# Channel-mix stage: the router's products turned round, VectorE put in TensorE's order, one normalisation on ScalarE, the time-mix output added to h by a DMA

## The chip, the cores and the metric

One core of one Trainium2 chip. TensorE (PE, with its weight load PEld), VectorE (DVE), ScalarE (ACT) and GpSimd (POOL) each run their own instruction stream in order; SyncE (SP) issues DMAs. The engines wait for one another by semaphores. The metric is the device time of one execution in microseconds.

## The reference

A block of four sequences of 1024 rows with 512 features. A modulated layer norm gives h. Then time-mix, channel-mix, and a mixture of eight experts; here only what the change touches:

```python
x = x + jnp.einsum('btc,dc->btd', r * wkv, tm_Wout)       # x is h; this is "o" (time-mix output)
h2 = _layernorm(x, ln2_g, ln2_b)
xr2 = cm_mu_r * h2 + (1.0 - cm_mu_r) * _shift(h2)
xk2 = cm_mu_k * h2 + (1.0 - cm_mu_k) * _shift(h2)
r2 = jax.nn.sigmoid(jnp.einsum('btc,dc->btd', xr2, cm_Wr))
k2 = jnp.square(jax.nn.relu(jnp.einsum('btc,dc->btd', xk2, cm_Wk)))
x = x + r2 * jnp.einsum('btc,dc->btd', k2, cm_Wv)
...
x = x + ga * (the above);  h = _layernorm(x) * (1 + cb) + sb      # "h3"
logits = jnp.einsum('bsd,ed->bse', h, Wr)                  # the router, 8 experts
```

## The kernel before

The rows are handled in 32 tiles of 128. The kernel runs stage after stage: time-mix (to about 464 us), channel-mix with the router (to about 909 us), shared and then routed experts, and the combination. Every fp32 product is made of three products with operands split in a high and a low part (`product`, L418 and on: lines L424, L425, L426), twelve matmuls of 512 columns for a 128x512x512 product. Rows are turned by four 128x128 transposes (L435).

Within a stage each engine has a list of steps with lags (`sweep`, L91, and `in_turn`, L104): in iteration t the engine does each step in the order of the list, for tile t minus the lag. The order of the list is thus the order of the engine's instructions, written by hand. A helper `Steps` counts a semaphore up step by step; `done(n, name)` is the count at which that step of tile n is over.

The channel-mix stage, for one tile:

- SP loads h and o from HBM (`load_ho`, L585), GpSimd adds them to x2 (`x2`, L784), SP stores x2 (`store_x2`, L601) and loads it again later as x2r (`load_x2`, L625).
- VectorE takes statistics and moments (`stats_2`, `moments_2`), GpSimd makes rstd from them (`rstd_2`, two 128x1 operations), VectorE makes xh = (x2 - mean) * rstd (`xhat_2`, L1261).
- TensorE turns xh (`t2`), ScalarE scales it into h2T (`h2T_of`). VectorE sets the first column (`first_col_2`, L1268), GpSimd takes the difference to the shifted row (`diff_2`, L798), VectorE makes eight 128x128 mixes (`mixes_2`, L1274), ScalarE and VectorE split them (`mix2_hi`, `mix_lo_2`).
- TensorE multiplies (`r2`, `k2`); ScalarE makes sr2 and k2; TensorE turns k2 (`tk`), ScalarE and VectorE split it (`k2hi`, `k2lo`), TensorE multiplies by the value weights (`cv`). VectorE makes y (`y_of`, L1296).
- GpSimd does y + x2r, times the gate, plus x (`x3`, `gated`, `xres`, L804 to L822: three 128x512 operations).
- VectorE takes statistics of the result, GpSimd its rstd (`rstd_3`), VectorE makes h3 in two steps (`scaled_3` L1311, `h3_of` L1324), TensorE turns it (`t3`), ScalarE and VectorE split it (`h3hi`, `h3lo`, L1333).
- The router (L1673): for each of four chunks, h3_hi and then h3_lo are the stationary operand and the 16 columns of `wrt_hl` (router weights, high and low part) the moving one, eight matmuls. VectorE adds the two halves of the 16 columns into logits (`logits_out`, L1338, two instructions).

TensorE's list is r2 of tile t, tk of t-1, t3 of t-4, k2 of t, t2 of t+2, the router of t-4, cv of t-1 (L1694).

## Time and profile before

| | us |
|---|---|
| median of three runs (1963.12, 1964.3, 1970.59) | 1964.3 |
| profiled execution, span from first to last instruction | 1967.3 |
| PE busy | 1751.4 (89%) |
| DVE busy | 1323.2 (67%) |
| ACT busy | 716.7 (36%) |
| POOL busy | 575.9 (29%) |

The profiled execution's own time is not shown apart from its span; its time is read as the span, 1967.3 us. The busy shares are means over stages that differ: TensorE is nearly full in the time-mix stage and in the expert stages, which the change leaves alone but for one store in time-mix. What the change is worth is to be read in the channel-mix stage, in the waits of its engines and in the timeline of one tile. The page's row of the granted TensorE clock shows full speed as 9 and falls to 8 in the slices of that stage.

### The profile page before, as it was taken

What the parts mean: (1) busy time and instruction counts of PE and PEld (TensorE: products, weight loads), DVE (VectorE), ACT (ScalarE), POOL (GpSimd) and SP (SyncE); (2) the same over time, 40 slices, a digit from 0 to 9 for tenths busy, and PEclk for the clock granted to TensorE, in tenths of its full rate; (3) what the DMA queues carried; (4) which work ended last, traced back from release to release, by engine and by line L of the source; (5) the groups of instructions that cost most, each with busy time, mean ns of one, the idle gap of its engine ahead of it and who ended that gap; (6) DMA issues with size and microseconds to landing.
All of it is one profiled execution on the core that took longest, in us unless ns stands there. A gap on an engine that the chain in (4) does not pass through costs nothing.

```text
span 1967.3 us, 29963 instructions
## 1 busy us (share of the span) xinstructions
PE 1751.4 (89%) x9188; PEld 1523.2 (77%) x9188; DVE 1323.2 (67%) x2361; ACT 716.7 (36%) x1146; POOL 575.9 (29%) x691
## 2 busy tenths in 40 slices
PE   4599999997899999997999999999999999999800
PEld 0488888885777777776899999998999999999800
DVE  4899999965898898877432333326666666666566
ACT  2344444443433343333111111115554554554322
POOL 0343333323776676643144410000000000000076
PEclk8799999998998888887999999999999999999955
DMA  8333333327544334322455521105667767667387
GB/s 322 115 122 116 116 116 116 116 84 255 199 145 149 133 134 144 128 89 83 148 181 186 185 92 43 43 22 187 240 231 248 241 230 248 238 232 248 108 260 252
DMA packets 140152, 321.82 MB, mean 164 GB/s; under 512 B 20184, under 2 KB 20184, under 8 KB 134864
## 3 DMA queue, kind: packets, MB, share of 16 engines
q1 hardware_dynamic: 116080, 258.94, 39.4%
q0 software_dynamic: 12800, 41.95, 6.5%
q10 hardware_dynamic: 11232, 20.45, 2.7%
q8 instruction: 18, 0.29, 0.1%
q14 instruction: 22, 0.18, 0.0%
HBM read 213.23 MB, written 108.05 MB: 163 GB/s over the span
## 4 chain that ended last, share of the span: by engine, by line
PE 74%; DVE 14%; POOL 4%; issue 4%; DMA 3%; ACT 1%; SPq 0%; DVEq 0%; POOLq 0%; ACTq 0%
PE bank L424 17%; PE bank L426 17%; PE bank L425 17%; DVE mix L1280 5%; PE bank L1730 5%; PE bank L1728 5%; PE bank L1729 5%; PE bank L435 4%; POOL cb_y L863 3%; PE bank L1722 2%; DVE xh L1265 2%; DVE h_lo L1335 1%; PE bank L1678 1%; DMA stage<-in_w_k 1%; PE bank L1679 1%
## 5 line engine op out<-in xcount | busy, mean ns | idle before, releaser
L424 PE MATMUL bank<-gu_hi,ex_x_hi 128*128 128x352 f32 x1136 | 382.0, 336 | 0.8 <-DVE gu_lo L1362 0.8
L426 PE MATMUL bank<-gu_hi,ex_x_lo 128*128 128x352 f32 x1136 | 369.5, 325 | 0.0
L425 PE MATMUL bank<-gu_lo,ex_x_hi 128*128 128x352 f32 x1136 | 369.2, 325 | 0.0
L863 POOL DMA_INDIRECT cb_y<-expert_out_rows,slots x64 | 69.2, 1081 | 738.9 <-DMA expert_out_rows<-y_rows 719.7
L1478 DVE TENSOR_TENSOR hid<-bank,sg_t 128x352 f32<-128x352 f32 x142 | 74.5, 525 | 307.6 <-ACT sg_t L1015 307.6
L424 PEld LDWEIGHTS bank<-gu_hi,ex_x_hi 128*128 128x128 f32 x1136 | 216.1, 190 | 1.2 <-issue 1.2
L425 PEld LDWEIGHTS bank<-gu_lo,ex_x_hi 128*128 128x128 f32 x1136 | 216.1, 190 | 0.0
L426 PEld LDWEIGHTS bank<-gu_hi,ex_x_lo 128*128 128x128 f32 x1136 | 215.2, 189 | 0.0
L1015 ACT ACTIVATE sg_t<-bank 128x352 f32<-128x352 f32 x142 | 65.8, 464 | 396.6 <-PE bank L426 396.6
L1728 PE MATMUL bank<-dn_hi,hid_hi 128*128 128x512 f32 x426 | 168.0, 394 | 3.1 <-DVE hid_lo L1482 3.1
L1730 PE MATMUL bank<-dn_hi,hid_lo 128*128 128x512 f32 x426 | 168.2, 395 | 0.0
L1729 PE MATMUL bank<-dn_lo,hid_hi 128*128 128x512 f32 x426 | 166.3, 390 | 0.0
L1356 DVE TENSOR_TENSOR ex_x_lo<-bank,ex_x_hi 128x512 fp32r<-128x512 f32 x110 | 75.7, 688 | 82.7 <-ACT ex_x_hi L968 60.0
L1501 DVE TENSOR_TENSOR gu_lo<-raw,gu_hi 128x2816 fp32r<-128x2816 f32 x39 | 120.2, 3082 | 1.4 <-ACT gu_hi L1034 1.4
L424 PE MATMUL bank<-w_r_hi,xm_hi 128*128 128x512 f32 x256 | 103.8, 405 | 14.4 <-DVE h1T L1208 10.0
L1280 DVE SCALAR_TENSOR_TENSOR mix<-diff,vecs,h2T 128x128 f32<-128x128 f32 x256 | 107.6, 489 | 1.6 <-POOL diff L801 1.6
L424 PE MATMUL bank<-w_k_hi,xm_hi 128*128 128x512 f32 x256 | 105.9, 414 | 0.0
L1034 ACT ACTIVATE gu_hi<-raw 128x2816 fp32r<-128x2816 f32 x39 | 99.8, 2559 | 13.1 <-issue 10.5
L1217 DVE SCALAR_TENSOR_TENSOR stage<-diff,vecs,h1T 128x128 f32<-128x128 f32 x384 | 102.7, 340 | 2.6 <-POOL diff L769 2.6
L425 PE MATMUL bank<-w_r_lo,xm_hi 128*128 128x512 f32 x256 | 102.2, 399 | 0.0
L426 PE MATMUL bank<-w_r_hi,xm_lo 128*128 128x512 f32 x256 | 102.2, 399 | 0.0
L425 PE MATMUL bank<-w_k_lo,xm_hi 128*128 128x512 f32 x256 | 100.6, 393 | 0.0
(214 smaller groups left out, 3999.8 us busy)
## 6 DMA issues: line engine op xcount, KB each, us to landing
raw<-in_ex_gu SPq DMA_DIRECT2D x39, 1408.0 KB, 6.6
expert_in_rows<-zero_rows SPq DMA_DIRECT2D x32, 624.0 KB
raw<-in_ex_dn SPq DMA_DIRECT2D x39, 512.0 KB, 7.5
ex_x<-expert_in_rows SPq DMA_DIRECT2D x78, 256.0 KB, 2.7
expert_out_rows<-y_rows ACTq DMA_DIRECT2D x78, 256.0 KB, 2.0
h_rows<-h_t SPq DMA_DIRECT2D x64, 256.0 KB, 2.6
x_t<-in_x SPq DMA_DIRECT2D x32, 256.0 KB, 2.8
timemix_rows<-o_t SPq DMA_DIRECT2D x32, 256.0 KB, 2.0
```

The lines of the kernel that those rows point to most:

```text
L424: pe.matmul(acc, act_hi[i], w_hi[i], start=(i == 0), stop=False)
L425: pe.matmul(acc, act_hi[i], w_lo[i], start=False, stop=False)
L426: last = pe.matmul(acc, act_lo[i], w_hi[i], start=False, stop=(i == chunks - 1))
L435: last = pe.transpose(bank[:, c * P:(c + 1) * P], rows[:, c * P:(c + 1) * P], ident[:])
L863: pool.indirect_dma_start(rows[:, pair % 2, a, :], None, ys_d, bass.IndirectOffsetOnAxis(ap=slots[:, k, n:n + 1], axis=0)).then_inc(arrive ...
L1034: act.activation(flat_of(gu_hi, t), raw[t.p][:, 0:C * GU], ACT.Copy).then_inc(rw_hi_act.sem, 1)
L1217: last = dve.scalar_tensor_tensor(mix1[:, m, c, :], diff1[:, c, :], vecs[:, mu, c:c + 1], h1T[:, t.p, c, 0:P], ALU.mult, ALU.add)
L1280: last = dve.scalar_tensor_tensor(mix2[:, m, c, :], diff2[:, c, :], vecs[:, mu, c:c + 1], h2T[:, t.p, c, 0:P], ALU.mult, ALU.add)
L1501: dve.tensor_tensor(flat_of(w_lo, t), raw[t.p][:, cols], flat_of(w_hi, t).bitcast(F32), ALU.subtract).then_inc(rw_lo_vec.sem, 1)
L1728: pe.matmul(PS_Y[:], hid_hi[:, c, :], dn_hi[w][:, c, :], start=start and c == 0, stop=False)
L1729: pe.matmul(PS_Y[:], hid_hi[:, c, :], dn_lo[w][:, c, :], start=False, stop=False)
L1730: last = pe.matmul(PS_Y[:], hid_lo[:, c, :], dn_hi[w][:, c, :], start=False, stop=stop and c == FK - 1)
```

## The change

The router is turned round: the router weights, padded to 128 columns, are stationary, and h3's high and low part, now side by side in `h3_hl`, are the 256 moving columns: four matmuls instead of eight. The result has experts along partitions; ScalarE copies it to `lg_t`, and two small fp32 matmuls against `halves` (two 8x8 identities one above the other) bring it back to rows and add the parts. VectorE copies the logits in one instruction. The router's lag goes from 4 to 5 and its place from behind t2 to behind t3. VectorE's list is reordered. xh is made by ScalarE in two passes (less the mean, then times rstd); GpSimd makes the negated mean. x2 is no longer made by GpSimd: its DMA queue adds the time-mix output o to h's rows in HBM (`add_o`, in GpSimd's time-mix list), SP loads x2 from there.

```diff
-            sweep(sp, NT, *in_turn((store_o, 3), (load_x, -5), (store_h, -3), (zero_part, 0), (first_ho, 1), (next_ho, 3)))
+            sweep(sp, NT, *in_turn((load_x, -5), (store_h, -3), (zero_part, 0), (first_x2, 1)))
...
-            sweep(sp, NT, *in_turn((later_ho, -5), (load_mod2, 0), (load_ahead, 1), (load_x2, 1), (store_xres, 2), (load_xr, 1), (store_h3, 3), (later_x2, -4)))
+            sweep(sp, NT, *in_turn((later_x2, -4), (load_mod2, 0), (load_ahead, 1), (load_x2r, 1), (load_xr, 1), (store_xres, 2), (store_h3, 3)))
...
+            def add_o(t):
+                row = pool.snap(t.n * P) if t.pair is not None else t.n * P
+                pool.wait_ge(*o_act.done(t.n, "o"))
+                pool.wait_ge(h_out[t.p], 16 * t.half + 16)
+                pool.tensor_tensor(pool_one[:, t.p:t.p + 1], eps[:], eps[:], ALU.add)
+                pool.dma_start(h_d[bass.ds(row, P), :], o_t[:, t.p, :], accum_op=ALU.add).then_inc(o_out[t.p], 16)
...
-            sweep(pool, NT, *in_turn((diff, -1), (x_rstd, -4), (rw, 1), (h_rstd, -3)))
+            sweep(pool, NT, *in_turn((diff, -1), (x_rstd, -4), (add_o, 3), (rw, 1), (h_rstd, -3)))
...
-                pool.tensor_tensor(x2_t[:, t.p, :], hin_t[:, t.p, :], oin_t[:, t.p, :], ALU.add).then_inc(x2_pool.sem, 1)
...
+                pool.tensor_tensor(less_mean2[:, t.p, :], mv2[:, t.p, 0:1], minus_one[:], ALU.mult).then_inc(ln2_pool.sem, 1)
...
-            sweep(pool, NT, *in_turn((diff_2, -1), (x3, 2), (rstd_3, 3), (rstd_2, -3), (gated, 2), (xres, 2), (x2, -4)))
+            sweep(pool, NT, *in_turn((diff_2, -1), (router_zeros, 1), (x3, 2), (gated, 2), (xres, 2), (rstd_3, 3), (rstd_2, -3)))
...
+            def xhat_2(t):
+                if t.back(2).real():
+                    act.wait_ge(*t2_pe.done(t.back(2).n, "turned"))
+                act.wait_ge(*ln2_pool.done(t.n, "rstd"))
+                act.activation(xh2[:, t.p, :], x2_t[:, t.p, :], ACT.Identity, bias=less_mean2[:, t.p, :],
+                               scale=1.0).then_inc(xh2_act.sem, 1)
+                act.wait_ge(*xh2_act.done(t.n, "centred"))
+                act.activation(xh2[:, t.p, :], xh2[:, t.p, :], ACT.Copy, scale=rstd2[:, t.p, :]).then_inc(xh2_act.sem, 1)
...
+            def logits_by_expert(t):
...
+                act.activation(flat(lg_t[:]), PS_LG[:, 0:2 * P], ACT.Copy).then_inc(lg_act.sem, 1)
...
-            sweep(act, NT, *in_turn((sr2_of, 0), (k2hi, 1), (h3hi, 4), (mix2_hi, -1), (k2_of, 0), (h2T_of, -2),
+            sweep(act, NT, *in_turn((xhat_2, -2), (sr2_of, 0), (router_hi, 2), (k2hi, 1), (h3hi, 4), (logits_by_expert, 5), (mix2_hi, -1), (k2_of, 0), (h2T_of, -2),
...
-                dve.tensor_scalar(xh2[:, t.p, :], x2_t[:, t.p, :], mv2[:, t.p, 0:1], rstd2[:, t.p, :], ALU.subtract,
-                                  ALU.mult).then_inc(xh2_vec.sem, 1)
...
-                dve.tensor_scalar(lg_part[:, t.p, :], PS_LG[:, 0:8], 1.0, None, ALU.mult).then_inc(lg_vec.sem, 1)
...
-                dve.tensor_tensor(logits[:, bass.ds(t.n, 1), :].rearrange("p a e -> p (a e)"), lg_part[:, t.p, :],
-                                  PS_LG[:, 8:16], ALU.add).then_inc(lg_vec.sem, 1)
+                dve.tensor_copy(logits[:, bass.ds(t.n, 1), :].rearrange("p a e -> p (a e)"),
+                                PS_LR[:, 0:E]).then_inc(lg_vec.sem, 1)
...
             def router(t):
...
                 for c in range(C):
-                    pe.matmul(PS_LG[:, 0:16], h3_hi[:, c, :], wrt_hl[:, c, :], start=c == 0, stop=False)
-                    last = pe.matmul(PS_LG[:, 0:16], h3_lo[:, c, :], wrt_hl[:, c, :], start=False, stop=c == C - 1)
+                    last = pe.matmul(PS_LG[:, 0:2 * P], wrt_hl[:, c, :], h3_hl[:, c].rearrange("p h t -> p (h t)"),
+                                     start=c == 0, stop=c == C - 1)
...
+            def by_row(t):
...
+                pe.wait_ge(*lg_act.done(t.n, "by_expert"))
+                pe.matmul(PS_LR[:, 0:E], lg_t[:, 0, :], halves[:], start=True, stop=False)
+                pe.matmul(PS_LR[:, 0:E], lg_t[:, 1, :], halves[:], start=False, stop=True).then_inc(lg_pe.sem, 1)
-            sweep(pe, NT, *in_turn((r2, 0), (tk, 1), (t3, 4), (k2, 0), (t2, -2), (router, 4), (cv, 1), (first_shared, 3)))
+            sweep(pe, NT, *in_turn((r2, 0), (tk, 1), (t3, 4), (router, 5), (k2, 0), (t2, -2), (by_row, 5), (cv, 1), (first_shared, 3)))
+            pe.wait_ge(*lg_vec.done(NT - 1, "copied"))
```

VectorE's list (L1377) is given by its instructions. One iteration in the channel-mix stage before (h2T is the first column; xr_t the residual of `stats_3`, x_t the x2 of `stats_2`; bridge_col a small copy that waits for the statistics):

```order
L1271 TENSOR_TENSOR h2T<-h2T,keep 128x4
L1305 BN_STATS st<-xr_t 128x6
L1255 BN_STATS st<-x_t 128x6
L467 COPY bridge_col<-eps 128x1
L1309 BN_AGGR mv<-st 128x2
L1265 TENSOR_SCALAR xh<-x_t,mv,rstd 128x512
L467 COPY bridge_col<-eps 128x1
L1259 BN_AGGR mv<-st 128x2
L1280 SCALAR_TENSOR_TENSOR mix<-diff,vecs,h2T 128x128 x8
L1335 TENSOR_TENSOR h_lo<-bank,h_hi 128x512
L1293 TENSOR_TENSOR k_lo<-bank,k_hi 128x512
L1286 TENSOR_TENSOR xm_lo<-mix,xm_hi 128x1024
```

The same twelve places after the change:

```order
L1270 TENSOR_TENSOR h2T<-h2T,keep 128x4
L1300 TENSOR_TENSOR y_t<-bank,sr 128x512
L1279 SCALAR_TENSOR_TENSOR mix<-diff,vecs,h2T 128x128 x8
L1292 TENSOR_TENSOR k_lo<-bank,k_hi 128x512
L1334 TENSOR_TENSOR h_hl<-bank,h_hl 128x4x128
L1285 TENSOR_TENSOR xm_lo<-mix,xm_hi 128x1024
L1304 BN_STATS st<-xr_t 128x6
L472 COPY bridge_col<-eps 128x1
L1308 BN_AGGR mv<-st 128x2
L1261 BN_STATS st<-x_t 128x6
L472 COPY bridge_col<-eps 128x1
L1265 BN_AGGR mv<-st 128x2
```

xh is gone, y and the mixes stand directly behind the first column, k_lo ahead of the split of h3, and both statistics with their moments behind xm_lo.

GpSimd's iteration in the same stage before (x2r_t and the two y_t/xr_t rows are x3, gated and xres; var and rstd belong to `rstd_3`, then `rstd_2`):

```order
L801 TENSOR_TENSOR diff<-h2T 128x512
L807 TENSOR_TENSOR y_t<-y_t,x2r_t 128x512
L826 TENSOR_TENSOR var<-mv,eps 128x1
L828 TENSOR_TENSOR rstd<-var,minus_half 128x1
L794 TENSOR_TENSOR var<-mv,eps 128x1
L796 TENSOR_TENSOR rstd<-var,minus_half 128x1
L815 TENSOR_TENSOR pool_col<-eps 128x1
L816 TENSOR_TENSOR y_t<-y_t,mod 128x512
L822 TENSOR_TENSOR xr_t<-xr_t,y_t 128x512
L790 TENSOR_TENSOR x_t<-hin_t,oin_t 128x512
```

and after:

```order
L792 TENSOR_TENSOR diff<-h2T 128x512
L798 TENSOR_TENSOR y_t<-y_t,x2r_t 128x512
L806 TENSOR_TENSOR pool_col<-eps 128x1
L807 TENSOR_TENSOR y_t<-y_t,mod 128x512
L813 TENSOR_TENSOR xr_t<-xr_t,y_t 128x512
L817 TENSOR_TENSOR var<-mv,eps 128x1
L819 TENSOR_TENSOR rstd<-var,minus_half 128x1
L784 TENSOR_TENSOR var<-mv,eps 128x1
L785 TENSOR_TENSOR less_mean<-mv,minus_one 128x1
L787 TENSOR_TENSOR rstd<-var,minus_half 128x1
```

The three large operations now follow one another directly behind diff, both rstd chains stand last, and the add into x_t is gone.

## Rows read from the trace of the kernel before

**Rows 1.** Busy time by stretch: PE, PEld, DVE, ACT, POOL, granted clock, DMA.

```profile
520.00:840.00 320.00, 292.64 (x1357) 239.70 (x1355) 285.24 (x587) 123.57 (x240) 220.54 (x246) 0.89 0.40 137
```

**Rows 2.** Who waited for whom, 500 to 890 us: total us, times, longest.

```profile
DVE y_t L1301 <- PE bank L426: 41.0, 26, 4.0
...
PE bank L1678 <- DVE h_lo L1335: 33.8, 28, 2.0
```

**Rows 3.** Timeline of PE: start us, us, instruction, idle before it in brackets.

```profile
700.16 0.39 PE L424 MATMUL bank<-w_r_hi,xm_hi 128*128 128x512 f32 x1
...
706.55 0.60 PE L435 MATMUL bank<-ident,xh 128*128 128x128 f32 x4
...
708.30 0.28 PE L1678 MATMUL bank<-wrt_hl,h_hi 128*128 128x16 f32 x1 [1.15 <-DVE h_lo L1335]
...
709.21 0.48 PE L424 MATMUL bank<-w_v_hi,k_hi 128*128 128x512 f32 x1
...
713.65 0.39 PE L424 MATMUL bank<-w_r_hi,xm_hi 128*128 128x512 f32 x1
```

**Rows 4.** Timeline of DVE, one tile without a wait.

```profile
727.19 0.69 DVE L1301 TENSOR_TENSOR y_t<-bank,sr 128x512 f32<-128x512 f32 x1 [1.20 <-PE bank L426]
...
729.73 1.39 DVE L1265 TENSOR_SCALAR xh<-x_t,mv,rstd 128x512 f32<-128x512 f32 x1
...
731.19 3.17 DVE L1280 SCALAR_TENSOR_TENSOR mix<-diff,vecs,h2T 128x128 f32<-128x128 f32 x8
...
736.63 1.78 DVE L1320 SCALAR_TENSOR_TENSOR h_t<-xr_t,mv,mod 128x512 f32<-128x512 f32 x1
...
739.22 0.69 DVE L1301 TENSOR_TENSOR y_t<-bank,sr 128x512 f32<-128x512 f32 x1
```

**Rows 5.** Timeline of DVE from 861 us.

```profile
861.49 0.16 DVE L1271 TENSOR_TENSOR h2T<-h2T,keep 128x4 f32<-128x4 f32 x1
861.57 0.69 DVE L1305 BATCH_NORM_STATS2 st<-xr_t 128x6 f32<-128x512 f32 x1
862.29 0.16 DVE L467 COPY bridge_col<-eps 128x1 f32<-128x1 f32 x1
...
862.94 5.15 DVE L1280 SCALAR_TENSOR_TENSOR mix<-diff,vecs,h2T 128x128 f32<-128x128 f32 x8 [0.41 <-POOL diff L801]
...
869.27 1.23 DVE L1286 TENSOR_TENSOR xm_lo<-mix,xm_hi 128x1024 fp32r<-128x1024 f32 x1
870.41 0.75 DVE L1320 SCALAR_TENSOR_TENSOR h_t<-xr_t,mv,mod 128x512 f32<-128x512 f32 x1
```

**Rows 6.** Timeline of POOL in the same stretch.

```profile
862.79 1.27 POOL L807 TENSOR_TENSOR y_t<-y_t,x2r_t 128x512 f32<-128x512 f32 x1
...
865.01 1.39 POOL L816 TENSOR_TENSOR y_t<-y_t,mod 128x512 f32<-128x512 f32 x1
866.54 1.39 POOL L822 TENSOR_TENSOR xr_t<-xr_t,y_t 128x512 f32<-128x512 f32 x1
```

**Rows 7.** Line of y (L1301): ns min/median/max, first and last start us.

```profile
L1301 DVE TENSOR_TENSOR y_t<-bank,sr x32: 682/692/693, 492.5 to 892.5; 128x512 f32<-128x512 f32 x32
```

**Rows 8.** Groups of ACT, 520 to 840 us: busy us, mean ns | idle before.

```profile
L950 ACT ACTIVATE k_t<-k_t 128x512 f32<-128x512 f32 x24 | 15.2, 633 | 0.8
```

**Rows 9.** A DMA issue of POOL; ACT and POOL in one time-mix tile.

```profile
L850 POOL DMA_DIRECT2D y_rows<-h_rows x32: 577/582/842, 963.7 to 1143.0; - x32
...
260.42 0.60 ACT L916 ACTIVATE o_t<-bank 128x512 f32<-128x512 f32 x1 [4.02 <-PE bank L426]
...
263.94 1.29 POOL L777 TENSOR_TENSOR stage<-stage,sr_more 128x512 f32<-128x512 f32 x1 [3.59 <-ACT stage L900]
```

**Rows 10.** Timeline of ACT and PE where the channel-mix stage begins.

```profile
463.71 0.60 ACT L916 ACTIVATE o_t<-bank 128x512 f32<-128x512 f32 x1 [4.00 <-PE bank L426]
...
464.70 0.55 PE L435 MATMUL bank<-ident,xh 128*128 128x128 f32 x3 [1.09 <-DVE xh L1265]
```

**Rows 11.** Timeline of DVE where the stage ends.

```profile
904.67 0.69 DVE L1335 TENSOR_TENSOR h_lo<-bank,h_hi 128x512 fp32r<-128x512 f32 x1 [2.15 <-ACT h_hi L962]
```

153 lines of the change are left out of this document (74 added, 79 removed).

## Prediction

> **What bounds the kernel now.** First the busy time by stretch: in the channel-mix stage TensorE is busy 293 of 320 us and VectorE 285, at a granted clock of 0.89 [rows 1]. Neither alone is the limit, so the waits come next. Two are long and point at each other: TensorE waits 33.8 us for VectorE's h_lo ahead of the router, VectorE waits 41.0 us for a product of TensorE ahead of y [rows 2]. That is a loop of one tile: y, mixes, h_lo on VectorE; router, value product on TensorE; y again. TensorE's timeline shows its price. Two products and three turns run without a gap from 700.16 to 707.15; then it idles 1.15 us; from 708.30 the eight narrow router products, from 709.21 the twelve of the value product, at 713.65 the next tile [rows 3]. A product of twelve takes 2.76 us at full rate (706.55 less 700.16, less two turns that let the next start after 0.44, halved). The value product took 4.44: part of it ran at 1.2 instead of 2.4 GHz, as the granted clock of 0.89 says too. In a tile where VectorE had no wait, y to y was 12.03 us [rows 4]; the tile above was 13.49 by TensorE. Over 31 intervals of y it is 400.0 us, 12.90 each [rows 7].
>
> **What is hidden in VectorE's 12.03 us.** One and the same work has several durations. The eight mixes take 3.17 us in the tile without a wait [rows 4] and 5.15 from 862.94, where three 128x512 operations of GpSimd run beside them, the first a little earlier, the last to just before their end [rows 5, 6]; the scaling of h_t takes 1.78 or 0.75 [rows 4, 5]. So such an operation stops VectorE. In the tile of rows 4 one fell on the mixes (gated), the others on xh and the scaling. Two more make 1.98 us more: 0.99 each. The Trainium skill (SBUF — State Buffer, Who interferes with whom) states it as a port that GpSimd and a VectorE instruction with two SBUF inputs hold in turns, each for its whole length. By that rule the sum would be the same, since the trace agrees with it.
>
> **The change, part by part.** *Router.* It moves behind the next tile's h3 turn and uses the h_lo of the tile before, done an iteration ago. The wait of 1.15 us and the one-tile loop go. Four products of 256 columns (half of 0.23 each, 0.46 us) and two small ones (0.11 each, as the router's eight in 0.91) replace 0.91 us. TensorE then needs 6.99 (700.16 to 707.15), 0.46, 0.22 and 2.76: some 10.4 us a tile at full rate.
>
> *Normalisation.* VectorE loses xh, 1.39 us with what holds it up. ScalarE gains two passes of about 0.63 [rows 8], 1.3 us a tile, and a copy of 256 columns, below 0.6. It is busy 124 of 320 us [rows 1], and xh is needed only by the turn behind TensorE's second product: hidden. If ScalarE were late, that turn would be.
>
> *x2.* GpSimd loses the addition of h and o, which holds up the scaling: 1.78 becomes 0.75.
>
> *VectorE's order.* The mixes stand right behind first column and y. They wait for GpSimd's diff, and y releases GpSimd's x3, gated and xres exactly when the mixes run. The trace holds this sequence once, from 861.49: first column, diff, x3, and mixes held up three times, xm_lo at 869.27 [rows 5, 6]. So what leaves xh and the scaling comes back in the mixes. I add the new iteration up from this stretch: first column to xm_lo 7.78; xm_lo 1.14; statistics and two small instructions 0.72 and 0.16, twice, 1.76; scaling and h3 0.75 with 0.10 behind the first, 1.60; logits 0.16: **12.44**. GpSimd's two rstd chains now stand last, across scaling and h3, which hold the port; its next diff may start 0.1 late. I take **12.5 us** a tile. Bounds: 11.4 if one of the three operations falls behind the mixes; 13.25, between the mean of 12.90 and the 13.49 above, if the loop gains nothing in these tiles.
>
> *Transfer.* o is added to h by a DMA that GpSimd issues in time-mix. Issuing one costs GpSimd 0.58 to 0.84 us, with the small instruction ahead about 1. It waits for o_t, done at 261.02, and stands ahead of rw, which starts at 263.94 after 3.59 us idle [rows 9]: 2.9 us are free, so it costs nothing. Behind it rw, one rstd and the next diff are queued. SP loses a store in this stage, and in the next a load and a store per tile; no engine of rows 2 waited for these. The accumulating transfer is in no row: from below it is a plain store, from above it has two tiles, over 20 us, until o_t is written again.
>
> *Ramp.* GpSimd ends time-mix with the last o (464.31) and its DMA, about 465.4; then come the first rstd, 1 us, and ScalarE's two passes. The first turn moves from 464.70 [rows 10] to about 467.7. Of these three us I let two be regained, because x2 no longer holds up the first mixes: +1, between -1 and +3.
>
> *End.* From the last y (892.5 [rows 7]) to the last h_lo (904.67 [rows 11]) it takes 12.2 us: x3, gated, xres, statistics, h3, turn, split. The turn queues there behind a router; with the router behind it I count 10.3, so -1.9 (at worst 0). The new by-row products and TensorE's wait for the last logits lie beside the split of the first expert weights, which VectorE does next; without that cover they cost about 1.
>
> **Sum.** 27 full intervals of 12.5 (337.5), the first two without h3 work 22.5, the last two without mixes, by TensorE's products and the turns between them, 15: 375.0 against 400.0, so -25.0. Ramp +1.0, end -1.9: **-26**. The profiled execution spans 1967.3, 3.0 above the median of 1964.3; against its own time this is 1941, and for the median **1938**. Each 0.1 us a tile is 2.7.
>
> **Rivals.**
> 1. *Fewer collisions.* At 11.4 a tile the sum is 345.3 for 400.0: 1964.3-54.7-0.9, 1909. For it: in the tile of rows 4 only one of the three operations met the mixes. Against: from 861.49 on, with the releases in the new order, all three did.
> 2. *The clock eats it.* When VectorE sets 12.5, TensorE idles 2.1 us a tile, and the product behind its idle time ran at half rate before. That cost 1.7 us (4.44 for 2.76): 10.4+1.7 is 12.1, still below 12.5. With two such stretches a tile takes 13.8: 27x13.8+37.5 is 410, so +10-0.9: 1973. For it: the idle time remains. Against: the slower TensorE, the less it idles, so it steadies itself.
> 3. *Slower: the accumulating DMA holds GpSimd.* Its place is between o_t and rw; past the free 2.9 us I count each us in full, 32 in a stage that TensorE fills. From 3.7 us on the whole gain is gone; at 4.5 it is 1964.3+51-26, 1989. For it: no row shows such a DMA. Against: plain issues at 0.58 to 0.84. The Trainium skill (SBUF — State Buffer, SBUF: two separate sides) speaks against this part of the change: a DMA issued by GpSimd gets no descriptors while VectorE runs certain copies in a two-port mode. By that rule the kernel would come out as in this rival wherever such an instruction outlasts the free time; no row here shows one beside a DMA of GpSimd.
>
> **How the numbers follow.** The forecast (1925 to 1952) gets 0.62; rival 1 0.15; rival 2, or another wait that leaves the loop as it was (1955 to 1975), 0.15; rival 3 0.08. The range takes in the forecast, rival 1 to its end (1908 with rounding) and the upper bound of a tile, 13.25, where only the ends gain: 357.8+37.5 is 395.3, so 1964.3-4.7-0.9, 1958. That is 1908 to 1958. A measurement of this kernel tells a change of about 0.5%, 10 us, from none. Faster means below 1954.5: the forecast and rival 1, 0.77. Same: most of rival 2, 0.15. Slower: rival 3, 0.08.
>
> **What would show it.** Right: y to y near 12.5 us, VectorE waiting for nothing but diff; the eight mixes at 5.1 us; scaling at 0.75; the router without a wait; xh on ScalarE near 1.3; the last o of time-mix at 464. Wrong: mixes at 3 or 4 us (rival 1); VectorE waiting for TensorE ahead of y, or a clock below 0.85 in the stage (rival 2); GpSimd's DMA above 3 us and the last o later (rival 3). The forecast falls if the interval lies outside 12.0 to 13.0.

## The result and the profile after

| | before | after |
|---|---|---|
| median, us (12 runs each) | 1969.5 | 1956.6 |
| profiled execution, span | 1967.3 | 1956.1 |
| first to last y in it | 400.0 | 376.6 |

The ratio is 0.9941, with a 95% interval of 0.9924 to 0.9957: some 12 us faster, where 26 were forecast. The time lies inside the range of the forecast (1908 to 1958), at its upper edge.

The stretch of [rows 1], after (PE, PEld, DVE, ACT, POOL busy, granted clock, DMA):

```profile
520.00:840.00 320.00, 283.86 (x1433) 237.90 (x1432) 294.77 (x558) 174.11 (x330) 183.51 (x258) 0.96 0.33 105
```

The clock rose from 0.89 to 0.96, GpSimd lost 37 us and ScalarE gained 51. VectorE is busier than before, 294.8 us, and sets the tile. The waits of the same stretch (total us, times, longest):

```profile
PE bank L429 <- DVE k_lo L1292: 36.1, 24, 2.0
...
DVE mix L1279 <- POOL diff L792: 13.5, 26, 0.7
...
DVE h_t L1319 <- issue: 4.9, 20, 0.2
```

VectorE's wait for the value product ahead of y and TensorE's wait for h_lo [rows 2] are both gone; VectorE waits for diff alone. The line of y, to be held against [rows 7]:

```profile
L1300 DVE TENSOR_TENSOR y_t<-bank,sr x32: 675/684/692, 498.0 to 874.6; 128x512 f32<-128x512 f32 x32
```

First to last y is 376.6 us; 375.0 were forecast. VectorE's timeline of one tile (start, us, instruction, idle before it):

```profile
696.50 0.17 DVE L1270 TENSOR_TENSOR h2T<-h2T,keep 128x4 f32<-128x4 f32 x1
696.84 0.69 DVE L1300 TENSOR_TENSOR y_t<-bank,sr 128x512 f32<-128x512 f32 x1 [0.17 <-issue]
697.82 5.33 DVE L1279 SCALAR_TENSOR_TENSOR mix<-diff,vecs,h2T 128x128 f32<-128x128 f32 x8 [0.29 <-POOL diff L792]
...
704.27 1.23 DVE L1285 TENSOR_TENSOR xm_lo<-mix,xm_hi 128x1024 fp32r<-128x1024 f32 x1
...
707.48 0.75 DVE L1319 SCALAR_TENSOR_TENSOR h_t<-xr_t,mv,mod 128x512 f32<-128x512 f32 x1 [0.25 <-issue]
...
709.19 0.68 DVE L1300 TENSOR_TENSOR y_t<-bank,sr 128x512 f32<-128x512 f32 x1
```

GpSimd and TensorE beside it:

```profile
697.74 1.29 POOL L798 TENSOR_TENSOR y_t<-y_t,x2r_t 128x512 f32<-128x512 f32 x1
...
699.27 1.33 POOL L807 TENSOR_TENSOR y_t<-y_t,mod 128x512 f32<-128x512 f32 x1
700.68 1.27 POOL L813 TENSOR_TENSOR xr_t<-xr_t,y_t 128x512 f32<-128x512 f32 x1
```

```profile
697.62 0.72 PE L1683 MATMUL bank<-h_hl,wrt_hl 128*128 128x256 f32 x4
```

From y to y it is 12.35 here and 12.89 in the next tile, 12.56 in the mean. The eight mixes take 5.33 us because x3 (697.74), gated (699.27) and xres (700.68) run beside them; scaling and h3 take 0.75 each. The router (L1683) has no wait before it; TensorE now waits for k_lo, up to 2.0 us a tile, since k_lo stands behind the mixes in VectorE's list. ScalarE's two passes of xh take 0.73 and 0.72.

So the tile is what the prediction had said. What it did not foresee lies ahead of the first y and behind the last. At the front of the stage, after (ACT, POOL, DVE, PE; the same place as [rows 10]):

```profile
466.29 0.60 ACT L906 ACTIVATE o_t<-bank 128x512 f32<-128x512 f32 x1 [4.00 <-PE bank L431]
...
467.11 0.86 POOL L770 DMA_DIRECT2D h_rows<-o_t  x1
467.70 0.40 POOL L775 MEMSET h2T<- 128x4 f32 x1
468.30 0.69 DVE L1261 BATCH_NORM_STATS2 st<-x_t 128x6 f32<-128x512 f32 x1 [5.29 <-POOL h2T L775]
...
470.32 0.72 ACT L930 ACTIVATE xh<-x_t,less_mean 128x512 f32<-128x512 f32 x1 [3.43 <-POOL rstd L787]
...
471.84 1.11 PE L440 MATMUL bank<-ident,xh 128*128 128x128 f32 x4 [5.65 <-ACT xh L933]
```

VectorE had nothing to do for 5.29 us: its first statistics wait for the memset of h2T's zero column, and the memset stands behind the last accumulating DMA in GpSimd's queue. Behind them rstd, xh and the first turn follow one by one. Before, the first turn came 0.39 us after the last o_t was written; now it is 4.95. At the end of the stage (the last y starts at 874.59), VectorE and then GpSimd's last xres:

```profile
880.96 0.75 DVE L1328 SCALAR_TENSOR_TENSOR h_t<-h_t,rstd,mod 128x512 f32<-128x512 f32 x1 [1.93 <-POOL rstd L819]
...
884.52 0.69 DVE L1334 TENSOR_TENSOR h_hl<-bank,h_hl 128x512 fp32r<-128x512 f32 x1 [2.74 <-ACT h_hl L966]
885.13 0.68 DVE L1304 BATCH_NORM_STATS2 st<-xr_t 128x6 f32<-128x512 f32 x1
...
890.98 0.69 DVE L1334 TENSOR_TENSOR h_hl<-bank,h_hl 128x512 fp32r<-128x512 f32 x1 [2.73 <-ACT h_hl L966]
```

```profile
878.33 1.82 POOL L813 TENSOR_TENSOR xr_t<-xr_t,y_t 128x512 f32<-128x512 f32 x1
```

The last xres is done at 880.15, but its statistics (885.13) stand behind h_lo of the tile before (884.52), which has to wait for that tile's own h3, turn and copy. From the last y to the last h_lo it takes 16.4 us, where [rows 7, 11] had 12.2.

### The profile page after: what moved, and what is told of

It reads as the page before. It is cut to its first block, busy times and chain, and to the rows that moved or that the text cites. A ratio compares the mean times of both kernels' runs of the same rounds, so it can differ in the third digit from the quotient of the medians.

```text
span 1956.1 us, 29976 instructions
## 1 busy us (share of the span) xinstructions
PE 1724.0 (88%) x9188; PEld 1504.5 (77%) x9188; DVE 1308.5 (67%) x2297; ACT 771.1 (39%) x1242; POOL 586.1 (30%) x758
## 4 chain that ended last, share of the span: by engine, by line
PE 67%; POOL 11%; issue 9%; DVE 6%; DMA 3%; ACT 1%; POOLq 1%; SPq 0%; DVEq 0%; ACTq 0%
PE bank L429 15%; PE bank L431 15%; PE bank L430 15%; PE bank L1743 5%; PE bank L1741 5%; PE bank L1742 5%; PE bank L440 4%; POOL cb_y L854 3%; PE bank L1735 2%; DVE mix L1279 2%; POOL y_t L798 2%; POOL xr_t L813 2%; POOL y_t L807 2%; DMA stage<-in_w_k 1%; POOL diff L792 1%
## 5 line engine op out<-in xcount | busy, mean ns | idle before, releaser
L1279 DVE SCALAR_TENSOR_TENSOR mix<-diff,vecs,h2T 128x128 f32<-128x128 f32 x256 | 156.6, 680 | 25.1 <-POOL diff L792 25.1
L429 PE MATMUL bank<-w_r_hi,xm_hi 128*128 128x512 f32 x256 | 102.5, 400 | 13.3 <-DVE h1T L1214 10.2
L1042 ACT ACTIVATE gu_hi<-raw 128x2816 fp32r<-128x2816 f32 x39 | 99.8, 2560 | 12.5 <-issue 10.8
L431 PE MATMUL bank<-w_r_hi,xm_lo 128*128 128x512 f32 x256 | 101.7, 397 | 0.0
L430 PE MATMUL bank<-w_r_lo,xm_hi 128*128 128x512 f32 x256 | 101.7, 397 | 0.0
```

Source lines behind the costliest of these rows:

```text
L429: pe.matmul(acc, act_hi[i], w_hi[i], start=(i == 0), stop=False)
L430: pe.matmul(acc, act_hi[i], w_lo[i], start=False, stop=False)
L431: last = pe.matmul(acc, act_lo[i], w_hi[i], start=False, stop=(i == chunks - 1))
L1042: act.activation(flat_of(gu_hi, t), raw[t.p][:, 0:C * GU], ACT.Copy).then_inc(rw_hi_act.sem, 1)
L1279: last = dve.scalar_tensor_tensor(mix2[:, m, c, :], diff2[:, c, :], vecs[:, mu, c:c + 1], h2T[:, t.p, c, 0:P], ALU.mult, ALU.add)
```

## The experiments

Where a run is said to be so many us from another, its median ratio to the kernel before, on the same chip, is compared with that of the other; 0.001 is 2 us. The kernel before, compared with itself (e3_before), came out at 1.0019, some 4 us, so a difference of that size alone shows nothing. The interval of a tile is the mean over the 24 tiles from the fifth to the twenty-ninth y of the profile.

| run | median us | ratio, 95% interval | interval of a tile |
|---|---|---|---|
| e3_before | 1970.9 | 1.0019 [0.9993, 1.0044] | 12.99 |
| e1_after | 1958.0 | 0.9941 [0.9922, 0.9960] | 12.56 |
| e1_no_gated | 1923.8 | 0.9768 [0.9737, 0.9799] | 11.54 |
| e1_extra_add | 1989.3 | 1.0100 [1.0067, 1.0133] | 13.58 |
| e2_old_order | 1936.9 | 0.9840 [0.9804, 0.9877] | 11.72 |
| e2_lo_first | 1923.6 | 0.9762 [0.9724, 0.9799] | 11.32 |
| e2_xhat_dve | 2004.0 | 1.0177 [1.0138, 1.0217] | 14.22 |
| e3_xhat_top | 1972.3 | 1.0014 [0.9993, 1.0035] | 12.98 |
| e2_router_back | 1960.9 | 0.9971 [0.9951, 0.9991] | 12.65 |
| e1_ends | 1950.3 | 0.9900 [0.9876, 0.9925] | 12.56 |
| e4_memset | 1954.6 | 0.9926 [0.9904, 0.9948] | 12.56 |
| e3_lo_first_ramp | 1929.8 | 0.9801 [0.9773, 0.9829] | 11.32 |
| e3_k_first_ramp | 1920.5 | 0.9757 [0.9729, 0.9785] | 11.06 |
| e4_front | 1913.0 | 0.9727 [0.9698, 0.9756] | 11.05 |

### A second profile of each kernel

No edit.

> The changed kernel as it is, a second profile of it beside the variants of this group. The first profile put it 11.2 us below the kernel before: +1.4 at the start (first turn of h at 54.4 instead of 52.9), +4.1 more up to the first y, -23.4 from first to last y, +4.5 more up to the last h_lo, and some +2.5 in the combination behind the last expert product. If the parts at the two ends of the channel-mix stage belong to the order of the queues, they come again within 0.5 us: first y at 498, last y at 874.6, last h_lo at 891. If the start and the combination are scatter of a profile, they move by a microsecond or more here.

> The kernel before, unchanged, for a second profile. What is asked: how far the stretches that the change does not touch scatter from one execution to the next. Over the profiles so far the first turn of h came at 52.5 to 54.4 us and the combination behind the last expert product took 101 to 109 us, but 98.9 in the one profile of before. Theory, scatter: here it takes 101 us or more. Rival, the change costs the combination 2 to 5 us: 98 to 100 again. The first to the last y should take 400 us within 3, and the last y to the last h_lo 12.1.

With two profiles of each kernel the span can be cut at the same six events (us; the last column is the prediction's term):

| stretch | before | again | after | again | means differ by | forecast |
|---|---|---|---|---|---|---|
| start to first turn of h | 52.9 | 52.9 | 54.4 | 53.6 | +1.1 | 0 |
| to the first y | 439.6 | 441.8 | 443.6 | 443.8 | +3.0 | +1.0 |
| to the last y | 400.0 | 393.1 | 376.6 | 374.0 | -21.3 | -25.0 |
| to the last h_lo | 12.1 | 12.1 | 16.4 | 16.3 | +4.2 | -1.9 |
| to the last expert product | 959.9 | 960.7 | 960.3 | 958.2 | -1.1 | 0 |
| to the last output rows | 98.9 | 102.0 | 101.4 | 101.7 | +1.1 | 0 |

The differences of the means add up to -13.0. From the last y to the last h_lo both kernels came again within 0.1 us, so that stretch belongs to the change. At the front the changed kernel came again within 0.2 us, the kernel before did not (439.6 and 441.8): from the first turn of h to the last output product its time-mix took 410.7 us in one profile and 412.5 in the other. From the end of the last o_t to the first y it takes 28.2 and 28.6 us before and 31.1 and 31.2 after, so some 2.8 us of the front belong to the change. The start and the combination are scatter: the second profile of before has 102.0 for the combination, as expected, and over all profiles of this study it runs from 98.9 to 109.4 in code that none of them touches. What I had not expected is that the stage of before scatters too: 393.1 in the second profile, 7 less than in the one that the prediction was made from. There the first ten tiles take 11.3 to 13.3 us, and most of the others 13.2 to 13.5.

The granted clock tells the short tiles from the long ones. Two neighbouring tiles of the first profile of before, the first of them that of [rows 4] (columns as in [rows 1]):

```profile
727.20:739.20 12.00, 10.99 (x58) 9.09 (x57) 11.66 (x24) 5.14 (x10) 9.07 (x10) 1.00 0.38 132
739.20:752.60 13.40, 12.15 (x57) 9.96 (x56) 11.77 (x25) 5.15 (x10) 9.06 (x10) 0.87 0.46 159
```

In the second one part of the value product ran at 1.2 instead of 2.4 GHz: it took 4.5 us from its first matmul to its last, where it took 3.0 in the first, and VectorE then waited 1.4 us for it ahead of the next y. TensorE had stood idle for h_lo just before, for 1.25 us in the second tile and 1.01 in the first. Of the first 27 tiles 22 are of this kind in the first profile and 17 in the second. They take 13.3 and 13.4 us in the mean, the others 11.9 and 11.8; five more of the short ones are the 7 us. That wait for h_lo is there in both kinds, but in 13 of the 15 short tiles VectorE does not wait for the value product. So the loop that the prediction starts from held up VectorE where the value product was slow, and hardly elsewhere.

In the changed kernel 8 of the first 27 tiles have such a slow value product (4.3 to 4.6 us) in each profile, and from the third tile on they take 12.3 to 12.9 us, as long as the others (12.2 to 12.9). At full clock a tile of the kernel before is thus shorter than one of the changed kernel. What the change gained in this stage is that a slow value product comes in fewer tiles and no longer lengthens a tile.

### What one operation of GpSimd costs

e1_no_gated, in `gated`, and e1_extra_add, in `xres`:

```diff
-                pool.tensor_tensor(pool_col[:], eps[:], eps[:], ALU.add)
-                pool.tensor_tensor(y_t[:], y_t[:], mod2[:, bass.ds(batch, 1), 0, :].rearrange("p a d -> p (a d)"),
-                                   ALU.mult).then_inc(res_pool.sem, 1)
+                pool.tensor_tensor(pool_col[:], eps[:], eps[:], ALU.add).then_inc(res_pool.sem, 1)
```

```diff
+                pool.tensor_tensor(spare[:], flat(mod2[:, 0])[:, 0:D], flat(mod2[:, 0])[:, D:2 * D], ALU.add)
                 pool.tensor_tensor(xr_t[:, t.p, :], xr_t[:, t.p, :], y_t[:], ALU.add).then_inc(res_pool.sem, 1)
```

> Leaves out GpSimd's multiplication by the gate (one of its three 128x512 operations a tile); the output is then that of a gate of one in this stage. Theory, GpSimd and VectorE hold up each other: in a tile VectorE's instructions with two SBUF inputs (eight mixes 3.2 us when free, xm_lo 1.14, scaling and h3 1.5) and GpSimd's operations (1.3 + 1.3 + 1.3 + 1.5 and the small ones) add up to nearly the 12.6 us of a tile, so without one of 1.3 the interval falls to 11.2 to 11.5, 30 to 38 us in the stage, about 1922. Rival 1, VectorE's own list is the limit and what holds it up only fills its waits: the mixes get shorter, VectorE waits for diff instead, the interval stays at 12.3 to 12.6 and the time within 8 us of the changed kernel. Rival 2, TensorE is next: the interval falls only to 11.8 or so, with k_lo ahead of the value product as the wait.

> One more 128x512 addition on GpSimd a tile, just ahead of the last of its three, from constant rows into a buffer that nobody reads: what the addition of h and o cost GpSimd before, put back without its data. Theory, the two engines hold up each other: +1.2 to 1.5 us a tile, 35 to 45 us in the stage, about 1997, and VectorE's mixes near 6.4 us a tile. Rival, GpSimd has room (183 of 320 us busy) and VectorE's held-up mixes are only the place where the operations fall: less than +0.4 a tile, under 12 us. The prediction counted the removal of the addition as 1 us a tile off VectorE's scaling.

The interval fell by 1.02 us, just short of what was expected, and rose by 1.02 where 1.2 to 1.5 were expected: 34 us less and 31 more than the changed kernel. The groups of the mixes, 520 to 840 us (busy us, mean ns of one | idle before it), first of the changed kernel, then without gated, then with one addition more:

```profile
L1279 DVE SCALAR_TENSOR_TENSOR mix<-diff,vecs,h2T 128x128 f32<-128x128 f32 x205 | 136.6, 733 | 13.5 <-POOL diff L792 13.5
```

```profile
L1277 DVE SCALAR_TENSOR_TENSOR mix<-diff,vecs,h2T 128x128 f32<-128x128 f32 x212 | 112.0, 595 | 13.5 <-POOL diff L792 13.5
```

```profile
L1280 DVE SCALAR_TENSOR_TENSOR mix<-diff,vecs,h2T 128x128 f32<-128x128 f32 x189 | 150.8, 865 | 11.5 <-POOL diff L792 11.5
```

Eight mixes at 733 ns are 5.86 us, at 595 they are 4.76, at 865 they are 6.92: the whole difference of a tile stands in this one group. An operation of 1.3 us costs 1.02 to 1.1 and not 1.3, since the mix that it holds up would have taken 0.34 by itself. VectorE's wait for diff stayed at 13.5 and 11.5 us, so rival 1 of the first run falls. One more addition of 128x512 on GpSimd thus costs the changed kernel what the prediction counted for the addition of h and o, 1 us a tile; the removal itself, in the old order, was not run apart.

### The order of VectorE's list

e2_old_order, VectorE's list:

```diff
-            sweep(dve, NT, *in_turn((first_col_2, -1), (pads, 1), (router_lo, 3), (y_of, 2), (mixes_2, -1), (k2lo, 1), (h3lo, 4),
-                                    (mix_lo_2, -1), (stats_3, 3), (moments_3, 3), (stats_2, -3), (moments_2, -3),
-                                    (scaled_3, 3), (h3_of, 3), (logits_out, 5), (first_shared, 4)))
+            sweep(dve, NT, *in_turn((pads, 1), (router_lo, 3), (y_of, 2), (first_col_2, -1), (stats_3, 3), (stats_2, -3),
+                                    (moments_3, 3), (moments_2, -3), (mixes_2, -1), (h3lo, 4), (k2lo, 1), (mix_lo_2, -1),
+                                    (scaled_3, 3), (h3_of, 3), (logits_out, 5), (first_shared, 4)))
```

e2_lo_first has in the place of the same three lines:

```diff
+            sweep(dve, NT, *in_turn((first_col_2, -1), (pads, 1), (router_lo, 3), (y_of, 2), (stats_3, 3), (stats_2, -3),
+                                    (moments_3, 3), (moments_2, -3), (h3lo, 4), (k2lo, 1), (mixes_2, -1), (mix_lo_2, -1),
+                                    (scaled_3, 3), (h3_of, 3), (logits_out, 5), (first_shared, 4)))
```

> The changed kernel with VectorE's list in the order that it had before (y, first column, both statistics, then the mixes, then h_lo and k_lo); router, ScalarE's xh and the transfer stay as changed. Theory, it counts on what GpSimd's three operations fall: here the first of them runs beside the statistics, which it did not hold up before, and two fall on the mixes instead of three; the interval is 11.9 to 12.4 us instead of 12.56, the time 5 to 18 us below the changed kernel, and the new order of VectorE's list is the part of the change that costs. Rival, what the change says of itself: VectorE has to follow TensorE's order, and the old list brings back the wait for the value product ahead of y; 12.9 us or more, 10 us or more above the changed kernel.

> The changed kernel with VectorE's list in a third order: first column, y, both statistics, h_lo, k_lo, and only then the mixes. Theory as above: while GpSimd does x3, gated and xres (3.9 us from 0.9 us after first column), VectorE does what has an operand in PSUM or only one operand (y, statistics, h_lo, k_lo: some 3.7 us), which the traces show at the same 0.69 beside GpSimd and alone; at most one of the eight mixes is held up, where it was three, 2.1 us a tile less, and TensorE gets k_lo earlier. The interval is 10.6 to 11.3, set by TensorE's 10.4, the last y comes 35 to 50 us earlier; with statistics ahead of h_lo the end loses less too: 1905 to 1922 in all. Rival, the two engines' operations fill the tile whatever the order, as a sum of what they hold (the leaving out of one operation gave 1.02 us, the adding of one cost as much): the interval stays within 0.3 of 12.56. Second rival, xm_lo now comes too late for TensorE's next product: the interval 11.8 to 12.5 with TensorE waiting for xm_lo.

Both are faster than the changed kernel, by 20 and by 35 us. The old list even does better than the 11.9 that was expected at best; the third order, 11.32, comes out just above the 10.6 to 11.3 expected. With VectorE's list as it was before (xh gone, logits left at the end), the other parts of the change bring about 31 us; the new list gives 20 of them back. The reason that I had given for the old list, two held-up mixes a tile instead of three, was wrong: in its tiles, but for a few at the ends, three of the eight still last over 1.1 us. Its mixes and its waits, 520 to 840 us:

```profile
L1279 DVE SCALAR_TENSOR_TENSOR mix<-diff,vecs,h2T 128x128 f32<-128x128 f32 x214 | 136.7, 706 | 0.8 <-POOL diff L792 0.8
```

```profile
DVE y_t L1300 <- PE bank L431: 10.3, 21, 0.5
...
DVE mix L1279 <- POOL diff L792: 0.8, 2, 0.4
```

One mix takes 706 ns instead of 733, which is 0.2 us a tile. More comes from the wait for diff, 0.8 us in all instead of 13.5, or 0.5 a tile: behind first column the statistics run while GpSimd makes diff, where the changed list has only y to do. The small gaps ahead of scaling (4.9 us above, 0.2 a tile) go too, and the two small copies take 0.1 us a tile instead of 0.3, since neither any longer stands right behind the statistics that it waits for. Against this stands the rival's wait for the value product ahead of y, 0.5 us at most: it comes in nearly every tile, but at 11.72 us a tile and not at the rival's 12.9.

The third order shows the collisions plainly. VectorE and then GpSimd in one tile of e2_lo_first:

```profile
690.88 0.68 DVE L1261 BATCH_NORM_STATS2 st<-x_t 128x6 f32<-128x512 f32 x1
...
693.15 0.69 DVE L1334 TENSOR_TENSOR h_hl<-bank,h_hl 128x512 fp32r<-128x512 f32 x1 [1.31 <-ACT h_hl L966]
693.76 0.68 DVE L1292 TENSOR_TENSOR k_lo<-bank,k_hi 128x512 fp32r<-128x512 f32 x1
694.35 2.68 DVE L1279 SCALAR_TENSOR_TENSOR mix<-diff,vecs,h2T 128x128 f32<-128x128 f32 x8
698.16 1.22 DVE L1285 TENSOR_TENSOR xm_lo<-mix,xm_hi 128x1024 fp32r<-128x1024 f32 x1 [1.12 <-ACT xm_hi L939]
```

```profile
690.85 1.28 POOL L798 TENSOR_TENSOR y_t<-y_t,x2r_t 128x512 f32<-128x512 f32 x1
...
692.37 1.30 POOL L807 TENSOR_TENSOR y_t<-y_t,mod 128x512 f32<-128x512 f32 x1
693.75 1.30 POOL L813 TENSOR_TENSOR xr_t<-xr_t,y_t 128x512 f32<-128x512 f32 x1
```

h_lo and k_lo take 0.69 and 0.68 beside gated and xres, the second statistics 0.68 beside x3, and the eight mixes 2.68 in all where they took 5.33. The Trainium skill (SBUF — State Buffer, Who interferes with whom) says that a VectorE instruction with at most one SBUF input, outside certain two-port modes, does not contend with GpSimd; these rows agree. What limits the tile at 11.32 is no longer this: VectorE waits 1.31 us for ScalarE's h_hi and 1.12 for xm_hi, and TensorE is busy 301.8 of 320 us at full clock.

### xh on VectorE

In both, ScalarE's step goes and VectorE has the instruction of before again; in its list the step stands behind `(mix_lo_2, -1)` in e2_xhat_dve and ahead of `(first_col_2, -1)` in e3_xhat_top.

```diff
-                act.activation(xh2[:, t.p, :], x2_t[:, t.p, :], ACT.Identity, bias=less_mean2[:, t.p, :],
-                               scale=1.0).then_inc(xh2_act.sem, 1)
-                act.wait_ge(*xh2_act.done(t.n, "centred"))
-                act.activation(xh2[:, t.p, :], xh2[:, t.p, :], ACT.Copy, scale=rstd2[:, t.p, :]).then_inc(xh2_act.sem, 1)
...
+                dve.tensor_scalar(xh2[:, t.p, :], x2_t[:, t.p, :], mv2[:, t.p, 0:1], rstd2[:, t.p, :], ALU.subtract,
+                                  ALU.mult).then_inc(xh2_act.sem, 1)
```

> The changed kernel with xh made by VectorE again, one instruction behind xm_lo, where GpSimd does nothing. Theory, an instruction costs what it lasts at the place where it stands: 0.7 us a tile, the interval 13.2 to 13.4, some 20 us above the changed kernel. Rival, the prediction's price: 1.39 us a tile wherever it stands, as in the rows of before, 35 us or more. Third possibility, ScalarE's xh bought nothing because TensorE or GpSimd sets the tile: within 5 us.

> xh on VectorE as in the run before, but at the head of the iteration instead of behind xm_lo. There it took 0.54 us, yet TensorE waited up to 5.2 us for it ahead of t2, every second tile; so the 46 us were the place's and not the instruction's. Theory: here it is ready before TensorE comes to t2, the wait goes, and the interval is the changed kernel's 12.56 and 0.55 to 0.7: 13.1 to 13.3, 15 to 22 us above the changed kernel. Rival, the prediction's 1.39 a tile: 13.9 and more, 37 us or more above. Third possibility, TensorE still waits for xh: 14 or more.

Behind xm_lo it cost 46 us, more than either price. The instruction itself took 0.54 us; what cost was TensorE's wait for it (total us, times, longest):

```profile
PE bank L440 <- DVE xh L1262: 51.2, 22, 5.2
```

At the head of the list this wait is gone, the interval is 12.98 and the time 14 us above the changed kernel: 0.42 a tile, less than the 0.55 to 0.7 expected. So xh costs VectorE about half a microsecond where GpSimd is idle, and cost 1.39 in [rows 4], where x3 ran beside it:

```profile
729.56 1.28 POOL L807 TENSOR_TENSOR y_t<-y_t,x2r_t 128x512 f32<-128x512 f32 x1
```

The prediction's 1.39 is a price of the place. I had taken this lesson for the mixes but not for xh. In the sum it did no harm, since the sum was made from the rows of the new sequence.

### The router at its old place

```diff
-            sweep(pe, NT, *in_turn((r2, 0), (tk, 1), (t3, 4), (router, 5), (k2, 0), (t2, -2), (by_row, 5), (cv, 1), (first_shared, 3)))
+            sweep(pe, NT, *in_turn((r2, 0), (tk, 1), (t3, 4), (k2, 0), (t2, -2), (router, 4), (by_row, 5), (cv, 1), (first_shared, 3)))
```

> The changed kernel with the turned router at its old place, behind t2 and ahead of the value product, for the tile whose h3 was turned in the same iteration. Theory, the loop of one tile was a limit only because h_lo stood late in VectorE's list: the router may wait a little for h_lo, but VectorE's list sets the tile, 12.5 to 12.7, and the time stays within 5 us of the changed kernel. Rival, the prediction's first step: the loop over h_lo, router, value product and y comes back, VectorE waits for the value product ahead of y, 13.0 or more, 12 us or more above the changed kernel.

The interval is 12.65, the time 6 us above the changed kernel (3 by the medians of the two groups; the intervals of the two ratios overlap). TensorE waits for h_lo longer than before, and VectorE hardly for TensorE:

```profile
PE bank L1683 <- DVE h_hl L1334: 37.9, 25, 3.0
...
DVE y_t L1300 <- PE bank L431: 4.8, 6, 0.8
```

The wait that looked like the limit in [rows 2, 3] is here in full, 37.9 us in 320, and costs 0.1 us a tile. VectorE waits for the value product only in tiles where that was slow (4.0 to 4.6 us), 0.8 us at most; these 6 take 13.2 to 13.5 us, the others 12.0 to 12.9. So with VectorE's new list the loop of one tile holds up few tiles, and in the mean the router's new place is worth little in the middle of the stage. At the end of the stage the new place costs: from the last y to the last h_lo it takes 14.4 us here and 16.4 in the changed kernel (next section). What turning the router round is worth by itself was not run.

### The two ends of the stage

e1_ends: in time-mix, GpSimd and ScalarE get a step that acts in one iteration (the memset and `rstd_2` of tiles 0 and 1 behind the output DMA of tile 30; `xhat_2` of tiles 0 and 1 ahead of the last o_t), and VectorE one for statistics, scaling and h3 of tile 31.

```diff
-            sweep(pool, NT, *in_turn((diff, -1), (x_rstd, -4), (add_o, 3), (rw, 1), (h_rstd, -3)))
+            sweep(pool, NT, *in_turn((diff, -1), (x_rstd, -4), (add_o, 3), (first_rstd_2, 2), (rw, 1), (h_rstd, -3)))
...
-            sweep(act, NT, *in_turn((o_rows, 3), (sk, 1), (sr, 0), (rwhi, 2), (mix_hi, -1), (h1T_of, -2)))
+            sweep(act, NT, *in_turn((o_rows, 3), (sk, 1), (sr, 0), (rwhi, 2), (first_xhat_2, 2), (mix_hi, -1), (h1T_of, -2)))
...
-            sweep(dve, NT, *in_turn((first_col_2, -1), (pads, 1), (router_lo, 3), (y_of, 2), (mixes_2, -1), (k2lo, 1), (h3lo, 4),
+            sweep(dve, NT, *in_turn((first_col_2, -1), (pads, 1), (router_lo, 3), (y_of, 2), (mixes_2, -1), (k2lo, 1), (last_stats_3, 3), (h3lo, 4),
```

e4_memset moves the memset alone, to the same place in GpSimd's list:

```diff
-            sweep(pool, NT, *in_turn((diff, -1), (x_rstd, -4), (add_o, 3), (rw, 1), (h_rstd, -3)))
-
-            wait_h_rows(pool)
-            pool.memset(h2T[:, 1, :, P:P + 1], 0.0).then_inc(const_ready, 1)
+            sweep(pool, NT, *in_turn((diff, -1), (x_rstd, -4), (add_o, 3), (zero_column, 2), (rw, 1), (h_rstd, -3)))
```

> Both ends of the stage put in another order, nothing else. At the front the memset of h2T's zero column, the first two rstd (GpSimd) and the first two xh (ScalarE) stand ahead of the last output tile of time-mix; at the end VectorE takes statistics, scaling and h3 of the last tile ahead of h_lo of the tile before. Theory, queue order: the first turn comes at 467 instead of 471.8, the first mixes and y 3 to 5 us earlier (first y at 493 to 495), and from the last y to the last h_lo it takes 12 to 13 us instead of 16.4; in all 6 to 8 us less than the changed kernel, about 1949. Rival, something else is late at the front (the loads of x2r and of the shared weights, which the first x3 waits for): the first turn moves, but the first y stays at 497 to 498, and only the 4 us of the end are gained. Rival for the end, half-clock TensorE: the 16.4 us stay.

> The changed kernel with one instruction moved: the memset of h2T's zero column stands ahead of GpSimd's last DMA of time-mix output instead of behind it. VectorE's first statistics then come at 461 instead of 468.3. Theory, the whole queue is late and not that one instruction: the first rstd still stands behind the last DMA (its issue ends 1.1 us after the last o_t), so it and the first turn come only 1.0 to 1.3 us earlier, and the first y 0.5 to 1.3. Rival, the memset is the cause: the first turn comes 4 us or more earlier.

e1_ends came out 8 us below the changed kernel. Its front:

```profile
465.55 0.65 PE L440 MATMUL bank<-ident,xh 128*128 128x128 f32 x4 [0.59 <-ACT xh L923]
...
466.77 0.58 ACT L914 ACTIVATE o_t<-bank 128x512 f32<-128x512 f32 x1
```

The first turn of xh (465.55) now precedes the last o_t (466.77), and from the first turn of h to the first y it takes 440.1 us where it took 443.7. The end gained less than expected, 14.7 us from the last y to the last h_lo instead of 12 to 13:

```profile
879.91 0.75 DVE L1346 SCALAR_TENSOR_TENSOR h_t<-h_t,rstd,mod 128x512 f32<-128x512 f32 x1 [0.44 <-POOL rstd L827]
...
881.68 1.09 PE L440 MATMUL bank<-ident,ex_x 128*128 128x128 f32 x4
...
882.56 1.06 PE L440 MATMUL bank<-ident,h_t 128*128 128x128 f32 x4
```

The statistics follow the tile before at once (877.63) and h3 is done at 880.66, but its turn starts at 882.56: TensorE's queue has the by-row products of an earlier tile ahead of it, which wait 1.11 us for ScalarE's copy, and the turn of the first expert rows.

Two more orders lengthen the end, and e1_ends leaves both as they are. The first is the router's place. There is one buffer `h3_hl`: ScalarE writes a tile's h3_hi into it only when the router of the tile before has read it (`h3hi`), and that router now stands behind the turn in TensorE's list. The last turn of h3 and ScalarE's split behind it, in the changed kernel and then in e2_router_back, where the router stands ahead of the turn:

```profile
888.31 1.08 PE L440 MATMUL bank<-ident,h_t 128*128 128x128 f32 x4 [1.46 <-DVE h_t L1328]
...
890.35 0.60 ACT L966 ACTIVATE h_hl<-bank 128x512 fp32r<-128x512 f32 x1 [5.58 <-PE bank L1683]
```

```profile
888.27 1.09 PE L440 MATMUL bank<-ident,h_t 128*128 128x128 f32 x4 [0.16 <-DVE h_t L1328]
...
889.45 0.60 ACT L966 ACTIVATE h_hl<-bank 128x512 fp32r<-128x512 f32 x1 [4.74 <-PE bank L440]
```

From the start of the turn to h_lo it takes 2.67 us in the one and 1.81 in the other, and at the tile before 2.66 and 1.82; these two make most of the 2.0 us by which e2_router_back's end is shorter. The second is GpSimd's list: rstd of the last tile but one stands behind x3, gated and xres of the last, and VectorE waits 1.93 us for it ahead of h3 (880.96 above, and the same in e1_ends). In the kernel before that rstd stood between x3 and gated, and this h3 was done 4.9 us behind the last y instead of 7.1. No run moves it.

With the memset alone the order of the front shows:

```profile
463.07 0.69 DVE L1263 BATCH_NORM_STATS2 st<-x_t 128x6 f32<-128x512 f32 x1 [0.20 <-POOL h2T L775]
...
466.95 0.86 POOL L770 DMA_DIRECT2D h_rows<-o_t  x1
...
468.11 0.57 POOL L789 TENSOR_TENSOR rstd<-var,minus_half 128x1 f32<-128x1 f32 x1
...
470.32 0.90 PE L440 MATMUL bank<-ident,xh 128*128 128x128 f32 x3 [4.29 <-ACT xh L935]
```

VectorE's statistics come at once, but rstd still stands behind the last DMA; the first turn comes 3.6 us after the last o_t is written, where it was 4.95, and the first y 0.6 earlier against the first turn of h (1.3 against the last o_t). So of the 4.6 us the memset alone accounts for 1.4, and the rest is the queue as a whole, rstd and xh behind the last output tile.

### The orders put together

e3_lo_first_ramp has VectorE's list of e2_lo_first and the front of e1_ends. e3_k_first_ramp differs from it in one line:

```diff
-                                    (moments_3, 3), (moments_2, -3), (h3lo, 4), (k2lo, 1), (mixes_2, -1), (mix_lo_2, -1),
+                                    (moments_3, 3), (moments_2, -3), (k2lo, 1), (mixes_2, -1), (h3lo, 4), (mix_lo_2, -1),
```

e4_front is e3_k_first_ramp with the mixes and xm_lo of tile 0, and of no other, right behind first column:

```diff
-            sweep(dve, NT, *in_turn((first_col_2, -1), (pads, 1), (router_lo, 3), (y_of, 2), (stats_3, 3), (stats_2, -3),
-                                    (moments_3, 3), (moments_2, -3), (k2lo, 1), (mixes_2, -1), (h3lo, 4), (mix_lo_2, -1),
+            sweep(dve, NT, *in_turn((first_col_2, -1), (first_mixes_2, -1), (pads, 1), (router_lo, 3), (y_of, 2), (stats_3, 3), (stats_2, -3),
+                                    (moments_3, 3), (moments_2, -3), (k2lo, 1), (later_mixes_2, -1), (h3lo, 4), (later_mix_lo_2, -1),
```

> Two edits that each gained: VectorE's statistics, h_lo and k_lo ahead of the mixes (34 us below the changed kernel), and the front of the stage with the first two rstd and xh ahead of the last output tile of time-mix. Theory, the front is bound by the order of the queues whatever follows: first y 3.5 us earlier against the first turn of h, the rest as in the run of the first edit: 1918 to 1921. Rival, with the earlier mixes the first tiles wait for x2r or the weights instead: 1923.

> The same with h_lo behind the mixes again and only k_lo ahead of them. In the run with both ahead VectorE waited 1.0 to 1.3 us a tile for ScalarE's h_hi and 1.1 for xm_hi behind the mixes, and TensorE 0.6 for xm_lo; h_lo would fill the second of these waits and the first would go. Against it, the mixes start some 2 us earlier, while GpSimd is still in gated and then in xres: one more of them is held up by 1.0. Theory, counting both: 10.9 to 11.3 a tile where it was 11.32, 1908 to 1920. Rival, two or more mixes held up in full and nothing gained: 11.4 to 11.9 a tile, 1922 to 1935.

> Statistics and k_lo ahead of the mixes, h_lo behind them, the front's rstd and xh ahead of the last output tile, and for the first tile alone the mixes ahead of the statistics of the third. Theory, the 10.7 us that VectorE waited for the third tile's rows were what took the front's gain: the first product of the stage comes 8 to 9 us behind the last turn of the front as in e1_ends (where it came 8.3 us behind the first turn), the first y 439 to 441 us behind the first turn of h where it was 444.7 in e3_k_first_ramp, the interval stays at 11.06; 1914 to 1919 in all. Rival, the loads set the front in any order: the first y stays at 443 to 445.

The first of these was a miss: no gain at the front (444.0 us from the first turn of h to the first y, 442.7 in e2_lo_first), and 8 us slower as a whole, though the intervals of the two ratios overlap. The wait that took the gain (462 to 500 us):

```profile
DVE st L1279 <- DMA x_t<-h_rows: 10.7, 1, 10.7
```

In that list the statistics of the third tile stand ahead of the first mixes, and the third tile's rows can be loaded only when the last accumulating DMA has landed. That explains the missing gain, not the 8 us: first to last y takes 346.7 us against 345.3. In its profile the combination took 107.5 us against 101.5, the scatter seen above; whether that is the cause stays open. e3_k_first_ramp gained a quarter of a microsecond a tile, as counted. e4_front lets the first mixes pass, and its first y comes 438.1 us after the first turn of h, where it was 444.7 in e3_k_first_ramp and 440.1 in e1_ends: without the wait the gain of the front is there. It is the fastest kernel here, 1913.0 us, a ratio of 0.9727 [0.9698, 0.9756], with TensorE busy 303 of 320 us in the stage at a granted clock of 0.99.

## Why the prediction came out as it did

**The tile** was right. 12.5 us were forecast from rows of the old trace in the new sequence, 12.56 came in both profiles; so did the mixes at 5.3 (5.1), scaling at 0.75, the router without a wait, and diff as VectorE's only wait. xh on ScalarE took 1.45 (1.3) and stayed hidden. The step "what leaves xh and the scaling comes back in the mixes" is what e1_no_gated, e1_extra_add and e2_old_order show. Rival 1 with its 11.4 did not come, and the orders of e2 show what it would have taken. That the new order of VectorE's list is the part of the change that costs, some 20 us against the old list with everything else as changed, no part of the prediction considers.

**The baseline** of that term was too high. 400.0 us came from the one profile there was; the second has 393.1, with five fewer tiles in which the value product ran in part at 1.2 GHz. By the means the gain of the stretch is 21.3 and not 25.0. The median of three runs, 1964.3, was in turn 5 us below that of twelve, 1969.5; this adds 5 us to the distance from the forecast 1938 to the measured 1956.6 and is no part of the gain.

**End** is the step that failed: "The turn queues there behind a router; with the router behind it I count 10.3, so -1.9 (at worst 0)." It measured 16.4, so -1.9 became +4.2. I had followed the last tile through its own chain and left out what stands ahead of it in three queues. On VectorE, h_lo of the tile before comes before the statistics, and as nothing else is left to do, the last tile waits for the whole h3, turn and copy of the one ahead; e1_ends takes that order away and gets 1.7 us back. On TensorE, the very step that was to gain cost: with the router behind the turn, ScalarE's split waits for the router to free the one buffer, and with the router ahead again e2_router_back gets 2.0 us back. On GpSimd, rstd of the last tile but one stands behind the last xres, 1.93 us of waiting in the trace, which no run takes away. The three were not run together, and in e1_ends the last turn also waits 1.9 us in TensorE's queue behind the by-row products and the turn of the first expert rows (880.66 to 882.56), so they need not add up.

**Ramp** was forecast at +1 and measured at +3.0 from the first turn of h, +2.8 from the last o_t: the upper bound that was given. The step "Of these three us I let two be regained" failed in its first half: the first turn came 4.6 us later against the last o_t and not 3, because VectorE's statistics wait for a memset behind GpSimd's last DMA, where I had them done by then; moving the memset alone takes back 1.4. Some 1.8 were regained.

**Transfer** was right: the tiles of time-mix take 12.06 us between one o_t and the next in all four profiles, before and after, with GpSimd issuing the accumulating DMA. Rival 3 falls, although an issue took 0.86 us and more, above the 0.58 to 0.84 of the plain ones. So does rival 2: the granted clock in the stage rose, and the value products that were still slow lengthened no tile, as the prediction's 12.1 below 12.5 had it.

Together the ends missed by 8 us (End 6, Ramp 2), the baseline by 4; the remaining 1 us is stretches that scatter by themselves. The sign was right and the size was half. By its number the time lies in the band that was given to rival 2 or a wait that leaves the loop as it was (1955 to 1975); neither came, so that agreement is chance.

What stays open: why the granted clock fell in 22 tiles of before in one execution and in 17 in the other, and why the combination takes 98.9 in one execution and 109.4 in another.

## What to carry to other kernels

A change of order is worth what lands beside what: before pricing an instruction, see which instruction of the other engine will run next to it. Here the same list of work took 12.56, 11.72, 11.32 or 11.05 us a tile by order alone. Both lists at 11.32 and below put VectorE's instructions with an operand in PSUM or with one operand beside GpSimd's large ones; the best of them lets one mix a tile be held up again and fills a wait for ScalarE with h_lo instead. And walk the first two and the last two tiles through every in-order queue, not through their own chain of data: an instruction of another tile that stands ahead can cost nothing in the middle of a stage and its whole latency at the ends. The router's place behind the turn gained 0.1 us a tile in the middle here and cost 2.0 at the end.

## What the runs showed of the hardware

- In the changed kernel three of the eight mixes of a tile, those beside GpSimd's three large operations, last 1.28 to 1.46 us and the others 0.34. In e2_lo_first GpSimd's 128x1 operations, the longest 0.67, run beside the mixes: the first mix, beside the end of xres, takes 0.84, and the seven others stay at 0.34.
- xh as one VectorE instruction takes 0.54 us alone, less than a subtraction of the same size with an operand in PSUM (0.68), and 1.39 beside a GpSimd addition.
- An accumulating DMA of 256 KB into HBM takes GpSimd 0.86 to 1.14 us to issue (median 0.91 of 32) and lands after 3.7 to 9.0 (median 5.0), and the tiles of time-mix stayed at 12.06 us with it. That a DMA issued by GpSimd starves beside VectorE's copies, as the Trainium skill (SBUF — State Buffer, SBUF: two separate sides) warns, no run here showed.
- TensorE's granted clock: in the kernel before, a value product that ran in part at the lower of the two levels took 4.3 to 4.6 us instead of 3.0 and lengthened its tile by 1.4 to 1.6 us; in the changed kernel it took as long and lengthened no tile.
